# Second layer of a four-layer graph network: in every fourth step the third tile's rows too come from one-hot products instead of a gather

### What is the reference?

```python
x = _layernorm(x + _L0_gnn_ref(...))
# the second layer, 2048 nodes, 65536 edges sorted by dst, 64 channels in 8 heads of 8
xl = (x @ W_l.T + b_l).reshape(N, H, C)
xr = (x @ W_r.T + b_r).reshape(N, H, C)
e = (edge_attr @ W_e.T).reshape(-1, H, C)
m = jax.nn.leaky_relu(xl[src] + xr[dst] + e, LEAKY_SLOPE)
logits = jnp.einsum('ehc,hc->eh', m, att[0])
...                                  # softmax over the edges of each dst
agg = jax.ops.segment_sum(alpha[:, :, None] * xl[src], dst, num_segments=N)
...                                  # bias, residual, layer norm, relu
x = _layernorm(x + _L2_gnn_ref(...))  # third layer: gathers src and dst rows too
x = _layernorm(x + _L3_gnn_ref(...))
```

### Which lines change?

In the second layer, steps whose number leaves 3 when divided by 4 (`TWICE`) now gather two tiles and not three. Tile 2 of such a step is taken as tile 3 is: VectorE makes one more one-hot `ohX` in four parts, two in each of the two steps before; TensorE runs 48 more matmuls (`take_nearer`) behind those of `take_near`, and waits for all four parts before the first of them; ScalarE copies 128 columns and not 64 in that step. The row of ids that is broadcast for such a step is 128 entries longer. There is one buffer `ohX`. The near sums now stand in columns C to 2C of their bank.

```diff
@@ -44,7 +44,8 @@
 SLOTS = 2
 GS = 4
 FAR = G - 1
-IDW = P + EC
+IDW = 2 * P + EC
+TWICE = GS - 1
 SUMW = C + H1 + 1
 
 W8 = 8
@@ -176,7 +177,7 @@
         at = [0]
         tab3 = carve(low, at, [3, NB * HID], BF16)
         xs3 = carve(low, at, [3, NB * C], BF16)
-        idb = [carve(low, at, [P + EC], BF16) for _ in range(GS)]
+        idb = [carve(low, at, [IDW], BF16) for _ in range(GS)]
         ohT = [carve(low, at, [EC], BF16) for _ in range(SLOTS)]
         oh = [carve(low, at, [G, P]) for _ in range(SLOTS)]
         pay = [carve(low, at, [G, HID]) for _ in range(SLOTS)]
@@ -187,6 +188,7 @@
 
         at = [0]
         ohS = [carve(adj, at, [NB, P], BF16) for _ in range(SLOTS)]
+        ohX = carve(adj, at, [NB, P], BF16)
         ring = carve(adj, at, [GS * G * HID])
         node16 = carve(adj, at, [NB, P], F16)
         lky = carve(adj, at, [G * C])
@@ -277,6 +279,10 @@
                 for s in range(GS):
                     body(i * GS + s, s, i)
 
+        def far(layer, s):
+
+            return FAR - 1 if layer == "l1" and s == TWICE else FAR
+
         def first(q):
             return isinstance(q, int) and q == 0
 
@@ -366,7 +372,7 @@
                 turn(NQ // (NIX * GS) - 1, after[1])
 
             def landed(layer, s, i):
-                sp.wait_ge(S(f"{layer}_rows{s}"), i * (16 * FAR) + 16 * FAR)
+                sp.wait_ge(S(f"{layer}_rows{s}"), i * (16 * far(layer, s)) + 16 * far(layer, s))
                 sp.nop(nofuse=True)
 
             attrs_dram = io["edge_attr_16"].rearrange("(t p) k -> p t k", p=P)
@@ -472,7 +478,7 @@
                             if layer == "l1" and not (isinstance(t, int) and t == 0 and u == 0):
                                 pool.wait_ge(S(f"l1_spill{r}"), (NIX * t + u) * 16)
                             pool.nop(nofuse=True)
-                            for j in range(FAR):
+                            for j in range(far(layer, r)):
                                 pool.indirect_dma_start(dst(r, j), None, table[:, :],
                                                         bass.IndirectOffsetOnAxis(
                                                             idx[u][:, r * G + j:r * G + j + 1], 0)) \
@@ -540,12 +546,24 @@
                     if b % (NB // CUTS) == 0:
                         done(pe, f"{layer}_ohS", CUTS * q + b // (NB // CUTS))
                     for part in range(3):
-                        last = pe.matmul(kv[s % SLOTS][:, 0:C], ohS[s % SLOTS][:, b, :],
+                        last = pe.matmul(kv[s % SLOTS][:, C:2 * C], ohS[s % SLOTS][:, b, :],
                                          table(part, b), start=b == 0 and part == 0,
                                          stop=b == NB - 1 and part == 2, skip_group_check=True)
                     if between:
                         between(b)
-                last.then_inc(S(f"{layer}_near_ps"), 1)
+                if far(layer, s) == FAR:
+                    last.then_inc(S(f"{layer}_near_ps"), 1)
+
+            def take_nearer(q, s, i, table):
+
+                pe.wait_ge(S("l1_ohX"), i * CUTS + CUTS)
+                pe.nop(nofuse=True)
+                for b in range(NB):
+                    for part in range(3):
+                        last = pe.matmul(kv[s % SLOTS][:, 0:C], ohX[:, b, :], table(part, b),
+                                         start=b == 0 and part == 0, stop=b == NB - 1 and part == 2,
+                                         skip_group_check=True)
+                last.then_inc(S("l1_near_ps"), 1)
 
             wait_next("begunA_made")
             for a, n in ((0, 512), (512, QA - 512)):
@@ -588,7 +606,8 @@
             for k, (a, n) in enumerate(halves):
                 for j in range(G):
                     pe.transpose(ps[0:n, 6 + k, j * P:(j + 1) * P], split(dstC, G)[:, a:a + n, j], ident[:, :])
-                last = pe.transpose(ps[0:n, k, 0:P], split(srcF, G)[:, a:a + n, FAR], ident[:, :])
+                pe.transpose(ps[0:n, k, 0:P], split(srcF, G)[:, a:a + n, FAR], ident[:, :])
+                last = pe.transpose(ps[0:n, k, P:2 * P], split(srcF, G)[:, a:a + n, FAR - 1], ident[:, :])
             last.then_inc(S("idrow_ps"), 1)
 
             wait_next("idrow_made")
@@ -699,8 +718,9 @@
                 pe.nop(nofuse=True)
                 pe.transpose(ps[0:G * ED, s % SLOTS, 0:P], atr[s][:, :], ident[:, :]).then_inc(S("l1_tr"), 1)
 
-            def take1(q, s):
-
+            def take1(q, s, i):
+
+                xl = lambda part, b: tab3[:, part, b * P:b * P + C]
                 places = bring_places(q, 1)
                 done(pe, "l1_z", q - SLOTS)
                 done(pe, "l1_atT", q)
@@ -713,15 +733,17 @@
                         last = target(q, s, b // 4, b % 4, C, places, tab3[:, :, C:NB * P], False, b == NB - 2)
                         if b == NB - 2:
                             last.then_inc(S("l1_ga"), 1)
-                take_near("l1", q, s, lambda part, b: tab3[:, part, b * P:b * P + C], targets)
+                take_near("l1", q, s, xl, targets)
+                if s == TWICE:
+                    take_nearer(q, s, i, xl)
 
             def step1(q, s, i):
-                take1(q + 1, (s + 1) % GS)
+                take1(q + 1, (s + 1) % GS, i)
                 turn_attrs(q + 2, (s + 2) % GS, i + (s + 2) // GS)
             wait_next("tables_made")
             for q in range(2):
                 turn_attrs(q, q, 0)
-            take1(0, 0)
+            take1(0, 0, 0)
             steps(pe, step1)
 
             done(pe, "l1_near", NQ - 1)
@@ -875,14 +897,15 @@
 
                 for name in {"l1": ("ohT", "ohS"), "l2": ("ohT", "ohS"), "l3": ("ohS",)}[layer]:
                     done(act, f"{layer}_{name}", q - GS if name == "ohT" else CUTS * (q - GS) + CUTS - 1)
-                act.dma_start(idb[s % GS][:, :], ids_dram[bass.ds(q, 1), 0:P + EC].to_broadcast([P, P + EC])) \
+                wide = IDW if layer == "l1" and s % GS == TWICE else P + EC
+                act.dma_start(idb[s % GS][:, 0:wide], ids_dram[bass.ds(q, 1), 0:wide].to_broadcast([P, wide])) \
                     .then_inc(S(f"{layer}_ids{s % GS}"), 16)
 
-            def keep_near(layer, q, s, used, dst):
+            def keep_near(layer, q, s, used, dst, cols):
 
                 done(act, f"{layer}_near_ps", q)
                 done(act, used, q - GS)
-                act.activation(dst, kv[s % SLOTS][:, 0:C], ACT.Copy).then_inc(S(f"{layer}_near"), 1)
+                act.activation(dst, kv[s % SLOTS][:, cols], ACT.Copy).then_inc(S(f"{layer}_near"), 1)
 
             AHEAD = GS - 1
 
@@ -939,6 +962,8 @@
                 done(act, "l1_ga", q - SLOTS)
                 act.activation(atT[s % SLOTS][:, :], ps[0:G * ED, s % SLOTS, 0:P], ACT.Copy).then_inc(S("l1_atT"), 1)
                 if s < GS:
+                    if s + AHEAD == TWICE and not first(q):
+                        act.wait_ge(S("l1_ohX"), i * CUTS)
                     bring_ids("l1", q + AHEAD, s + AHEAD)
                     near1(q, s, i)
 
@@ -946,7 +971,8 @@
 
                 if not (isinstance(q, int) and q < GS):
                     act.wait_ge(S(f"l1_spill{s % GS}"), i * 16)
-                keep_near("l1", q, s, "l1_z", g64[s % GS][:, FAR * C:G * C])
+                n = far("l1", s)
+                keep_near("l1", q, s, "l1_z", g64[s % GS][:, n * C:G * C], slice((n - FAR + 1) * C, 2 * C))
             steps(act, attrs)
             attrs(NQ, GS, NQ // GS)
             for s in range(1, AHEAD):
@@ -995,7 +1021,7 @@
                 near2(q + 1, (s + 1) % GS)
 
             def near2(q, s):
-                keep_near("l2", q, s, "l2_near_tr", near[s % GS][:, :])
+                keep_near("l2", q, s, "l2_near_tr", near[s % GS][:, :], slice(C, 2 * C))
                 done(act, "l2_near_tr", q)
                 done(act, "l2_ga", q - SLOTS)
                 act.activation(atT[s % SLOTS][:, :], kv[s % SLOTS][0:C, P:2 * P], ACT.Copy) \
@@ -1143,6 +1169,7 @@
             wait_next("idrow_ps")
             for k, (a, n) in enumerate(halves):
                 v.tensor_copy(idrow[k][0:n, 0:P].bitcast(F16), ps[0:n, k, 0:P])
+                v.tensor_copy(idrow[k][0:n, P + EC:IDW].bitcast(F16), ps[0:n, k, P:2 * P])
                 last = v.tensor_copy(idrow[k][0:n, P:P + EC], ps[0:n, 6 + k, :])
             link(last)
             v.sem_inc(S("idrow_made"), 1)
@@ -1258,6 +1285,16 @@
                 v.tensor_tensor(ohS[s % SLOTS][:, part, :], ids[:, None, :].to_broadcast([P, NB // CUTS, P]),
                                 node16[:, part, :], ALU.is_equal).then_inc(S(f"{layer}_ohS"), 1)
 
+            def onehot_X(q, s, i, k):
+
+                if k == 0:
+                    done(v, "l1_near_ps", q - GS)
+                v.wait_ge(S(f"l1_ids{s}"), i * 16 + 16)
+                ids = idb[s][:, P + EC:IDW].bitcast(F16)
+                part = slice(k * NB // CUTS, (k + 1) * NB // CUTS)
+                v.tensor_tensor(ohX[:, part, :], ids[:, None, :].to_broadcast([P, NB // CUTS, P]),
```

(9 more changed lines are left out.)

### What did one profiled run look like?

How to read it: one execution, slowest core, us unless ns; L and a number is a source line. 1 busy time by engine, 2 the same in 40 slices (tenths; PEclk the granted TensorE clock), 3 DMA queues, 4 the chain that set the end, 5 groups by cost and what they waited for, 6 DMA issues and landing times.

```text
span 1921.7 us, 63690 instructions
## 1 busy us (share of the span) xinstructions
PE 1480.9 (77%) x20546; PEld 1145.5 (60%) x20547; DVE 1293.2 (67%) x2789; ACT 392.0 (20%) x1103; POOL 789.0 (41%) x807
## 2 busy tenths in 40 slices
PE   4566669957777777777348884599999999999776
PEld 2344533245666666656336663578888888888623
DVE  7766655277877777778888876656666666666602
ACT  0255530011111111111221111122222222222200
POOL 0000000047777777777100000556666666666100
PEclk8655569978988989999769997799999999999987
DMA  1000024235554554555113330653333333333310
GB/s 32 4 0 0 0 90 179 90 69 107 115 111 111 110 113 108 114 109 113 35 30 102 103 101 22 244 162 83 83 85 84 85 85 84 83 84 83 127 22 11
DMA packets 207697, 162.11 MB, mean 84 GB/s; under 512 B 121634, under 2 KB 192683, under 8 KB 205614
## 3 DMA queue, kind: packets, MB, share of 16 engines
q1 hardware_dynamic: 143437, 78.44, 14.1%
q0 software_dynamic: 25344, 38.98, 10.1%
q10 hardware_dynamic: 38880, 44.25, 8.9%
HBM read 123.73 MB, written 36.87 MB: 84 GB/s over the span
## 4 chain that ended last, share of the span: by engine, by line
PE 51%; DMA 15%; DVE 14%; issue 9%; SPq 6%; POOL 3%; ACT 2%; ACTq 1%; DVEq 0%; POOLq 0%
PE ps L543 11%; PE ps L830 10%; DMA adj<-xl_table,idx 8%; PE ps L766 7%; PE ps L532 5%; SPq L305 5%; DMA xl_rows<-adj 4%; PE ps L656 3%; PE ps L640 3%; PE ps L852 3%; DVE low L1206 3%; PE ps L798 3%; POOL adj L476 3%; PE ps L666 2%; DMA low<-step_ids 1%
## 5 line engine op out<-in xcount | busy, mean ns | idle before, releaser
L476 POOL DMA_INDIRECT adj<-xl_table,idx x396 | 394.8, 997 | 520.7 <-DMA idx<-srcI 400.3
L476 POOL DMA_INDIRECT adj<-a_table,idx x396 | 389.8, 984 | 480.4 <-DMA a_table<-adj 289.4
L543 PEld LDWEIGHTS ps<-low,adj 128*128 128x128 bf16 x12768 | 460.8, 100 | 92.8 <-issue 59.2
L543 PE MATMUL ps<-low,adj 128*128 128x64 bf16 x12768 | 493.4, 197 | 25.2 <-issue 14.9
L1258 DVE TENSOR_TENSOR adj<-low,adj 128x512 bf16<-128x512 f16 x1072 | 423.7, 416 | 19.6 <-DMA low<-step_ids 19.5
L532 PE MATMUL ps<-low 128*128 x3192 | 421.1, 210 | 0.0
L532 PEld LDWEIGHTS ps<-low 128*128 128x128 bf16 x3192 | 293.3, 101 | 5.1
L830 PE MATMUL ps<-low 128*128 128x128 f32 x1056 | 256.1, 324 | 1.5 <-ACT low L993 1.4
L1457 DVE TENSOR_TENSOR low<-ps,adj 128x384 f32<-128x384 f32 x132 | 73.5, 557 | 197.5 <-PE ps L798 197.5
L830 PEld LDWEIGHTS ps<-low 128*128 128x128 f32 x1056 | 158.1, 189 | 26.8 <-issue 2.3
L640 PE MATMUL ps<-low 128*128 128x128 bf16 x768 | 108.9, 295 | 81.1 <-issue 59.5
(11 more groups left out here) (301 smaller groups left out, 1568.3 us busy)
## 6 DMA issues: line engine op xcount, KB each, us to landing
low<-step_ids ACTq DMA_DIRECT2D x270, 160.0 KB
xl_rows<-adj SPq DMA_DIRECT2D x132, 128.0 KB
adj<-xl_rows SPq DMA_DIRECT2D x132, 128.0 KB, 2.1
adjacency<-adj SPq DMA_DIRECT2D x8, 2048.0 KB, 7.5
adj<-adjacency SPq DMA_DIRECT2D x8, 2048.0 KB, 18.7
adj<-in_edge_attr_dram SPq DMA_DIRECT2D x540, 8.0 KB
adj<-xl_table,idx POOLq DMA_INDIRECT x396
adj<-a_table,idx POOLq DMA_INDIRECT x396
```

The source lines that it names most:

```text
L476: pool.indirect_dma_start(dst(r, j), None, table[:, :], bass.IndirectOffsetOnAxis(idx[u][:, r * G + j:r * G + j + 1], 0)) \
L543: last = pe.matmul(kv[s % SLOTS][:, 0:C], ohS[s % SLOTS][:, b, :], table(part, b), start=b == 0 and part == 0, stop=b == NB - 1 and part = ...
```

### How fast was the old version?

| | before |
|---|---|
| median of three runs | 1930.43 us |
| profiled execution | 1923.48 us, span 1921.7 us |
| busy: PE / DVE / POOL / ACT | 1480.9 / 1293.2 / 789.0 / 392.0 us |
| gathers of the second layer (L476, xl_table) | 396, 997 ns each, 394.8 us busy |
| gathers of the third layer (L476, a_table) | 396, 984 ns each, 389.8 us busy |
| granted TensorE clock, 500 to 560, 680 to 740, 860 to 920 us | 0.91, 0.91, 0.97 |
| POOL, DVE instructions in 680 to 740 us | 47 and 141 |

### What was expected?

The prediction took the late one-hot, products, copy and addition to bound four steps at 15.8 us, 16.1 with TensorE's lower clock, against 15.4. Over 33 groups that made +23 us, less a little for drift: 1950 us, range 1912 to 1984.

### Did it help?

Run time went up by 0.73%.

The changed kernel takes 1940.70 us (median of nine runs, 1935.39 to 1943.98) against 1925.30 us (nine runs, 1918.52 to 1932.55): a ratio of 1.0073, 95% interval 1.0053 to 1.0093. It is slower by 15.4 us. In the two profiled executions the spans are 1921.7 and 1940.4 us; the start of VectorE's last addition of the second layer moved from 922.5 to 942.6 us, so the loss lies in that stage.

A forecast was written before the change was run, and what follows sets the result against it.

The forecast's parts named there:

- GpSimd sets the pace before: Second layer's steps: a gather costs 1.29 us, a step 3.86; 33 fewer gathers worth 43 us if other engines had room.
- VectorE and TensorE have little room: Second layer, four steps with the added work: VectorE 13.5 us, TensorE 14.9 at full clock, of the 15.4 taken now.
- The 3.36 us: TensorE's time from transpose to transpose in a second-layer step where nothing holds it; 13.4 us in four steps.
- The late order: Every fourth step: ten VectorE intervals (3.4 us), products 1.5, copy and hand-overs about 0.5, together 5.4 us; four steps 15.8.
- the two steps behind it: The two steps after the one with the new products, said to follow TensorE's pace, 2 x 3.36 us.
- The allowance for the clock: Four steps raised from 15.8 to 16.1 us for TensorE's lower clock, granted 0.91 in most of the stage.
- What decides is the order.: Second layer: the last one-hot part comes at the end of VectorE's step before; only then products, copy and addition follow.
- +0.7 us times 33 groups = 23 us: Second layer's total loss: each group of four steps 0.7 us longer, +23 us, less a little for drift.
- The other side: Late products absorbed by work ahead; VectorE's 13.5 us and a 1 us stall bind: 14.5 us, 1901 us; faster overall 0.19.

### Why was the prediction right?

The prediction was 1950 us, slower by over 0.5% at 60%; measured were 1940.7 us and 0.73% slower. Of the 9 us between the two times, 5 are the kernel before, which took 1930.43 us in the three runs the prediction started from and 1925.30 us in nine.

The cause of the outcome, each run set against the kernel before beside it: taking away the gather is worth 33 us (with eleven gathers and nothing in place of the twelfth the kernel took 1890.2 us against 1923.0), and what replaces it costs 48. The new products on TensorE alone give all of the gain back (1922.4 us against 1922.7 with the products and without making the one-hot), and making the one-hot on VectorE, late, adds between 15 and 16 us (1940.7 against 1925.3). These prices are shown. That the lateness, and not VectorE's four instructions as such, makes the last part is read from the trace and not shown by a run of its own.

- **GpSimd sets the pace before, and 33 gathers less would be worth at most 43 us.** Right as a bound. Measured are 33 us: without replacement a group of four steps fell from 15.45 to 14.36 us, since VectorE then waits for the near sums from TensorE.
- **VectorE and TensorE have little room.** Right, and TensorE mattered more than the prediction's order of thought had it. It forecast 14.9 us a group for TensorE at full clock; with the products and without the one-hot, 15.1 us were measured at full clock, and 15.49 in all, because in six of 32 groups the granted clock fell to 0.90 and they took 17 us. The 3.36 us that it read as TensorE's pace where nothing holds it has a wait inside, 0.70 us for ScalarE's copy of the transposed attributes (in the trace of the kernel before):

```profile
753.00 0.70 PE L707 MATMUL ps<-web,low 64*128 64x256 f32 x2 [0.70 <-ACT low L940]
```

- **The late order: the last part of the one-hot, then 48 products, the copy, the addition, 5.4 us for this step and 15.8 for four.** The trace has 5.63 and 15.83 us, and 24 of 32 groups take 15.8 to 15.9. The sum is this close partly because two misses cancel: the chain is 0.2 us longer, and the two steps behind it, 2 x 3.36 in the prediction, take 3.40 and 3.14, the second at VectorE's own pace. The allowance for the clock, up to 16.1 us, met 16.08 us by luck: it was reasoned from a granted clock of 0.91 in most of the stage, but the clock was full in most of it, and six groups of 17 us made up nearly all of the difference.
- **"What decides is the order."** This step holds only in part. In the changed kernel VectorE waits for near sums (45.4 of 48.0 us) and not for rows, as the chain has it. But with the same work in a better order (one-hot one step earlier) the kernel took 1952.2 us and not less, because VectorE's unbroken runs held up GpSimd's gathers: eleven of them took 16.5 us a group, and the rows came late. The prediction had no term for this. It is there in the changed kernel too, where eleven gathers need 15.8 us, more than the twelve of before and as much as the chain. With a PSUM reader put into VectorE's runs as well as the earlier one-hot the kernel took 1928.4 us, 10 us nearer to the kernel before than the changed kernel is. GpSimd's stretched gathers, 15.5 us a group, still set the pace there, so how much the order costs by itself stays open.
- **+0.7 us times 33 groups = 23 us.** The term was sized a little high: 0.63 us a group, 20 us between the first and the last fourth step, 18.7 us between the two spans and 15.4 us between the medians.
- **The other side: TensorE's late products absorbed, 14.5 us a group, 1901 us.** It did not come. TensorE in its present order needs 15.1 us with the products, so the work ahead that should absorb them was not there.

Prices here do not add. With the one-hot made and the products cut to a sixteenth, the kernel took 1940.0 us, no less than the changed kernel, although groups at a full clock took 14.7 us there. The clock was granted at 0.83 to 0.94 in its windows of the stage, against 0.93 to 1.00 in the changed kernel. In its trace the stage still ended 7.6 us sooner, and 6.7 us of that were lost behind it, where 64 matmuls that prepare the third layer ran at the lower level of the clock, 0.50 (14.4 us against 7.7). An explanation of the lower clock in the stage that fits, argued and not shown: TensorE waits for the last part of the one-hot in every group, so it has no lead left with which to bridge a stretch at the lower clock.

### What carries over to other kernels?

Where one engine paces a loop at 3.86 us a step, read the next engine's own pace in a step where nothing from outside holds it (here 3.36 us from transpose to transpose, a wait of 0.70 us included) before moving work there: the gain ends near that line, and the moved work begins to cost at it. Making work earlier for its reader can cost more than it saves: here it did, as it filled VectorE without a break while GpSimd gathered. So look at the length of the gathers as well as at the waits, and work out GpSimd's own time as the number of gathers times duration and gap. Price each half of an exchange by a run that leaves the other half out, and compare stretches at the same granted clock, as a run with less work can be granted less clock.

### What did the runs show of the hardware that was not expected?

**A gather can be held up by VectorE, at a certain timing.** A plain gather lasts 0.94 to 1.04 us. In the changed kernel 35 last longer than 1.3 us, most of them 2.72 us; in the kernel with the one-hot one step earlier two in a row last 3.30 and 2.63 us. The ends follow one rule. All 32 long gathers of the changed kernel's steps, and all 45 of the kernel with the earlier one-hot, end 0.89 to 0.92 us after the start of the reduction to logits (746.61 to 747.51, 734.50 to 735.41 and 737.43 to 738.34). With a copy from PSUM in the middle of the run, 30 end 0.89 to 0.90 us after the start of the reduction and 22 as long after the start of the copy (717.98 to 718.88), and the time fell by 24 us. Between its start and that point each long gather saw only VectorE instructions that read two operands from SBUF (comparisons with the ids, leaky relu, weights). The reduction reads one, and the copy none. The simplest reading, argued from these ends, is that the gather is held as long as such instructions follow each other, and is let go when the first of another kind starts. That is not enough for a hold-up: in the changed kernel 192 gathers began during such an instruction and weren't long. Where in VectorE's run a gather begins must matter: before the change, with the same kinds of instruction, three of 396 were long. Which point decides stays open. In the changed kernel the two engines had fallen into step, and the same gather was held in group after group.

The Trainium skill, page "SBUF — State Buffer", section "Who interferes with whom", tells of a pair of SBUF ports that VectorE and GpSimd share under an exclusive lock, by which one of them can fully block. A gather that stands for 1.8 us (744.80 to 746.61) and ends 0.90 us later agrees. The same section has it that a reduction never contends; ends that are counted from the start of the reduction agree with that too. It also infers that an instruction with both inputs in SBUF does not hold up the making of descriptors. Here gathers stayed held through a row of just such instructions, so for this case the measurement decides.

**TensorE's granted clock fell after short pauses, and not after all.** The windows of TensorE in the kernel with the earlier one-hot (busy, then granted clock):

```profile
717.00:718.00 1.00, 0.27 (x1) 1.00 0.20 29
718.00:719.00 1.00, 0.85 (x10) 1.00 0.18 17
719.00:720.00 1.00, 1.00 (x37) 0.88 0.51 130
720.00:721.00 1.00, 1.00 (x23) 0.50 0.73 201
...
723.00:724.00 1.00, 0.76 (x19) 0.91 0.18 33
```

TensorE had stood idle for 1.01 us before 717.52, resumed, and fell to the lower level (0.50, 1.2 GHz) some 2 us later, for about 3.4 us. In the changed kernel:

```profile
758.00:759.00 1.00, 0.19 (x7) 1.00 0.71 186
759.00:760.00 1.00, 0.27 (x1) 1.00 0.39 62
760.00:761.00 1.00, 0.96 (x14) 1.00 0.18 21
761.00:762.00 1.00, 1.00 (x41) 1.00 0.58 147
```

There it had paused 1.21 us (758.19 to 759.40) and kept the full clock, to 764 us and beyond. At the lower level the 48 products took 2.46 us, at the full one 1.56. What decides between the two was not tried.
